# Attention and mixture-of-experts kernel: q and k parts stored once, rests taken from PSUM, a last chain in two parts, expert tiles of 256 rows

**Profile.** One profiled execution on the slowest core, in us unless ns is written; L12 is line 12 of the kernel. 1 busy time (PEld: TensorE's weight loads), 2 busy tenths in 40 slices (PEclk: granted clock), 3 DMA queues, 4 the chain that ended last, 5 costly groups with the idle time before them and its releaser, 6 DMA issues.

```text
span 933.1 us, 28140 instructions
## 1 busy us (share of the span) xinstructions
PE 871.8 (93%) x11264; PEld 499.4 (54%) x11265; DVE 787.8 (84%) x1149; ACT 683.6 (73%) x1421; POOL 248.2 (27%) x256
## 2 busy tenths in 40 slices
PE   4866999998999999999999999899999999999996
PEld 2523444443454444445444444499999944444453
DVE  7988999997999999999999999844444499998773
ACT  4700888785888888888888888855555588877873
POOL 5771000002777200000000000022222267777300
PEclk9955999998999999999999999999999999998998
DMA  9997803037825032130303123022222151111051
GB/s 206 295 383 287 131 22 71 3 71 270 221 77 124 24 73 40 34 72 4 70 5 72 31 44 70 22 67 66 65 66 65 52 116 35 33 40 48 4 141 43
DMA packets 55471, 83.08 MB, mean 89 GB/s; under 512 B 9665, under 2 KB 32742, under 8 KB 55254
## 3 DMA queue, kind: packets, MB, share of 16 engines
q1 hardware_dynamic: 45192, 52.96, 24.0%
q0 software_dynamic: 9680, 28.26, 9.2%
q10 hardware_dynamic: 490, 0.29, 0.1%
HBM read 46.55 MB, written 34.93 MB: 87 GB/s over the span
## 4 chain that ended last, share of the span: by engine, by line
PE 74%; DVE 15%; DMA 4%; SPq 3%; issue 2%; POOL 1%; ACT 1%; DVEq 0%; ACTq 0%
PE ps L1199 26%; PE ps L1150 17%; DVE row_max L926 9%; PE ps L1128 9%; PE ps L1290 7%; PE ps L1299 7%; PE ps L1113 5%; SPq L466 3%; DVE w_sb L794 1%; DMA k_dram<-attn 1%; DMA qf<-max_dram 1%; DMA max_dram<-max_rows 1%; PE ps L1219 1%; PE ps L1283 1%; PE ps L1174 1%
## 5 line engine op out<-in xcount | busy, mean ns | idle before, releaser
L673 ACT ACTIVATE work<-ps 128x512 f32<-128x512 f32 x1024 | 555.3, 595 | 124.0 <-PE ps L1113 81.0
L926 DVE TENSOR_REDUCE row_max<-ps 128x1 f32<-128x1024 f32 x512 | 612.9, 1220 | 33.3 <-PE ps L1113 23.7
L1128 PE MATMUL ps<-kf,qf 60*128 60x512 bf16 (+4 forms) x1536 | 345.3, 321 | 16.4 <-DVE attn L785 8.2
L1150 PE MATMUL ps<-qf,kf 63*128 63x512 bf16 (+4 forms) x1536 | 338.5, 311 | 9.7 <-DMA qf<-max_dram 9.2
L1199 PE MATMUL ps<-work,vg 128*32 128x256 f32 x4096 | 330.0, 394 | 3.9 <-issue 3.4
L1150 PEld LDWEIGHTS ps<-qf,kf 63*128 63x128 bf16 x1536 | 92.0, 94 | 218.6 <-ACT work L673 178.6
L1113 PE MATMUL ps<-ahead_sb,diag 64*128 64x64 f16 x2560 | 194.2, 191 | 0.0
L1113 PEld LDWEIGHTS ps<-ahead_sb,diag 64*128 64x128 f16 x2560 | 160.3, 96 | 47.5 <-issue 3.9
L601 POOL DMA_DIRECT2D slot_y<-slot_out x71 | 38.4, 541 | 399.0 <-DVE slot_out L1039 398.8
L1128 PEld LDWEIGHTS ps<-kf,qf 60*128 60x128 bf16 x1536 | 106.5, 95 | 51.1 <-DVE row_max L926 22.8
L718 ACT ACTIVATE work<-ps,bias_cols 128x128 f32<-128x128 f32 x284 | 81.2, 368 | 61.9 <-PE ps L1290 61.9
(11 more groups left out here) (155 smaller groups left out, 469.2 us busy)
## 6 DMA issues: line engine op xcount, KB each, us to landing
qf<-q_dram SPq DMA_DIRECT2D x64, 192.0 KB, 5.2
kf<-k_dram SPq DMA_DIRECT2D x32, 192.0 KB, 6.0
vg<-v_dram SPq DMA_DIRECT2D x16, 384.0 KB, 7.4
slot_x<-picked POOLq DMA_DIRECT2D x1, 4608.0 KB, 15.3
slot_in<-slot_x SPq DMA_DIRECT2D x71, 64.0 KB, 1.8
slot_y<-slot_out POOLq DMA_DIRECT2D x71, 64.0 KB, 1.8
xn<-in_L_attn_x SPq DMA_DIRECT2D x8, 512.0 KB, 6.5
w_sb<-in_L_ffn_w POOLq DMA_DIRECT2D x2, 2048.0 KB
```

Source lines behind the costliest of these rows:

```text
L673: nc.scalar.activation(probs[:, slot % 2, h], ps[:, t % T_BANKS, :], ACT.Exp).then_inc(exp_done, 1)
L926: reduce(row_max[:, r % 2, h, qt % QT:qt % QT + 1], ps[:, pair(u):pair(u) + 2, :].rearrange("p b q -> p (b q)"), AX.X, ALU.max).then_inc(s ...
L1128: i = mm(bank[:, a - first:z - first], q[:, BEFORE if past else AFTER, :], kf[rows, hg, h // 2, a:z], start=n == 0, stop=n == len(parts_of ...
L1150: i = mm(bank[:, a - first:z - first], keys, qf[rows, hg, h // 2, AFTER if past else BEFORE, a:z], start=n == 0, stop=n == len(parts_of) - ...
```

**Timings so far.**

- median of 3 runs: 934.25 us (932.6 to 937.36)
- the profiled execution: 934.83 us, span 933.1 us
- busy: PE, PEld, DVE, ACT, POOL: 93%, 54%, 84%, 73%, 27%
- the chain that ended last: PE 74%, DVE 15%, DMA 4%, SP queue 3%
- 60 to 80 us: PEclk 0.50, DMA share 1.04, 412 GB/s
- 680 to 700 us (experts): PE busy 20.00 of 20, PEld 19.94, DVE 10.14, ACT 12.00
- stores to q_dram, k_dram: the last of batch 3 issued at 74.16 us
- expert stage: first transpose at 602.74 us, next attention product at 747.57 us

**Computes.**

```python
xn = layernorm(x)
qkv = (xn @ Wqkv + bqkv).reshape(B, L, 3, 16, 8)
scores = einsum('bqhd,bkhd->bhqk', q, k) / sqrt(8) - slope[h] * abs(q_pos - k_pos)
s = einsum('bhqk,bkhd->bqhd', softmax(scores), v).reshape(B, L, D) @ Wout + bout
...
xn2 = layernorm(xn) * gamma + beta
w, idx = top_k(softmax(xn2 @ gate_w), 2); w = w / sum(w)      # cw: w at idx, 0 elsewhere
h = gelu(einsum('bld,edh->eblh', xn2, w1) + b1)
out_e = einsum('eblh,ehd->ebld', h, w2) + b2
g = silu(einsum('ble,ebld->bld', cw, out_e) + xn)
x = x + s * g
```

**Change tried.**

- Part n of q and of k is written to DRAM once (3 parts for 6 copies), and the copies are made when the features are read: 18 loads for a head group instead of 6. The columns of Wqkv are permuted on ScalarE first, and qf is laid out with the two variants outside the two heads of a row.
- ScalarE writes only the first bf16 part from PSUM; VectorE takes the rest (product + bias - first part) from PSUM in pieces of 512 columns; ScalarE makes the second part and also normalizes batch 3. GpSimd makes the third as before.
- The first maxima are no longer loaded behind a wait for all stores. Some constants are loaded later; the values' rows are 72 instead of 96 wide for a tile.
- An expert tile has 256 rows, 39 tiles instead of 71. The second layer holds w2 (copied to a tile of its own by VectorE) and moves the hidden layer, so that its result is turned: ScalarE adds b2 on its way out of PSUM, and two transposes turn it back. The input takes two transposes too.
- The last chain (copy, turn, divide, turn, project, gate, store) goes in two parts of 256 columns, with the product of bout and the gate and the sum with x made ahead.

```diff
-FEATURE_LOADS = 6
+FEATURE_LOADS = 18
...
-VG = 96
+VG = GH * VH
+SPARE = 32 - VW
 CH = H // P
-NT = (2 * B * L) // P + E
+TILE = 2 * P
+NT = (2 * B * L) // TILE + E
...
-        q_dram = nc.dram_tensor("q_dram", (B, NH, HD, len(QK_PARTS), L), BF16, kind="Internal").ap()
-        k_dram = nc.dram_tensor("k_dram", (B, NH, HD, len(QK_PARTS), L), BF16, kind="Internal").ap()
+        q_dram = nc.dram_tensor("q_dram", (B, 3, HG, 2, HD, 2, L), BF16, kind="Internal").ap()
+        k_dram = nc.dram_tensor("k_dram", (B, 3, HG, 2, HD, 2, L), BF16, kind="Internal").ap()
...
             def load_features(b, hg):
 
                 for half in range(2):
-                    rows = slice(64 * half, 64 * half + QK_ROWS)
-
-                    def of(dram):
-                        heads = dram[bass.ds(b, 1), hg * GH:(hg + 1) * GH]
-                        return heads.rearrange("o (s e) d n q -> e (d n) (o s) q", e=2)[half]
-                    for v in (AFTER, BEFORE):
-                        sp.dma_start(qf[rows, hg, :, v], of(q_dram)).then_inc(feat_in[hg], 16)
-                    sp.dma_start(kf[rows, hg], of(k_dram)).then_inc(feat_in[hg], 16)
+                    for first, count in QUERY_RUNS:
+                        rows = slice(64 * half + first * HD, 64 * half + (first + count) * HD)
+                        part = QK_PARTS[first][0]
+                        q = q_dram[bass.ds(b, 1), part, hg, half].rearrange("o d s q -> o d (s q)").broadcast_to([count, HD, 2 * L])
+                        k = k_dram[bass.ds(b, 1), 0:count, hg, half].rearrange("o n d s q -> (o n) d (s q)")
+                        for v in (AFTER, BEFORE):
+                            sp.dma_start(qf[rows, hg, v].rearrange("r s q -> r (s q)"), q).then_inc(feat_in[hg], 16)
+                        sp.dma_start(kf[rows, hg].rearrange("r s q -> r (s q)"), k).then_inc(feat_in[hg], 16)
...
-            for b in range(B):
-                k_first = a_place["k", b, 1] + 1
-                for s, n, done, count in ((0, 0, a_read, k_first), (1, 2, a_read, k_first),
-                                          (0, 1, mid_ready, 2 * b + 1), (1, 1, mid_ready, 2 * b + 2),
-                                          (0, 2, q_split, b + 1), (1, 0, k_split, b + 1)):
-                    sp.wait_ge(done, count)
-                    rows = [i for i, part in enumerate(QK_PARTS) if part[0] == n]
-                    src = parts[b][1][:, 0:len(rows)] if s else parts[b][0][:, n:n + 1].broadcast_to([P, len(rows), L])
-                    sp.dma_start((q_dram, k_dram)[s][b, :, :, rows[0]:rows[-1] + 1].rearrange("h d n q -> (h d) n q"),
-                                 src).then_inc(proj_stored[b], 16)
-                if b == 0:
-                    sp.wait_ge(proj_stored[0], 16 * STORES)
-                    for hg in range(2):
-                        load_features(0, hg)
-                    sp.wait_ge(v_stored[0], 16)
-                    for hg in range(2):
-                        load_values(0, hg)
-            for b in range(B):
-                sp.wait_ge(proj_stored[b], 16 * STORES)
-                sp.wait_ge(v_stored[b % VT], 16 * (b // VT + 1))
...
+            def store_parts(b):
+
+                k_first = 4 * (b + 1)
+                for s, n, done, count in ((0, 0, first_ready, k_first), (1, 0, first_ready, k_first),
+                                          (0, 1, mid_ready, 2 * b + 1), (1, 1, mid_ready, 2 * b + 2),
+                                          (0, 2, q_split, b + 1), (1, 2, k_split, b + 1)):
+                    sp.wait_ge(done, count)
+                    sp.dma_start((q_dram, k_dram)[s][b, n].rearrange("g e d s q -> (g e d s) q"),
+                                 parts[b][s][:, n]).then_inc(proj_stored[b], 16)
+
+            store_parts(0)
+            sp.wait_ge(proj_stored[0], 16 * STORES)
+            for hg in range(2):
+                load_features(0, hg)
+            sp.wait_ge(v_stored[0], 16)
+            for hg in range(2):
+                load_values(0, hg)
+            for b in range(1, B):
+                store_parts(b)
+            load_maxima(0, 0, 0)
+            for b in range(1, B):
+                sp.wait_ge(proj_stored[b], 16 * STORES)
+            for tile in range(VT):
+                sp.wait_ge(v_stored[tile], 16 * (B // VT))
+            load_bias_rows(slice(2, 4), rows_in)
+            for dst, src in ((diag[:, NH // 4:], slope_diag[:, NH // 4:]), (wout_sb[:], Wout),
+                             (bout_bc[:], bout.partition_broadcast(P))):
+                sp.dma_start(dst, src).then_inc(rows_in, 16)
+            load_features(0, 2)
+            load_values(0, 2)
...
+            def norm_apply(b):
+
+                act.wait_ge(shift_ready, 1 if b == 0 else 2)
+                for t, x_tile in enumerate(norm_tiles(xn, b)):
+                    last = nc.scalar.activation(x_tile, x_tile, ACT.Identity, bias=shift[:, b, t:t + 1], scale=rstd[:, b, t:t + 1])
+                last.then_inc(xn_ready[b], 1)
+
+            def middle_parts(b):
+
+                for s in range(2):
+                    act.wait_ge(rest_ready, 4 * b + 3 + s)
+                    nc.scalar.activation(parts[b][s][:, 1], qk32[:, b % 2, s], ACT.Identity).then_inc(mid_ready, 1)
+
+            norm_apply(0)
             for n, (what, b, c) in enumerate(a_fills):
                 cols, src = slice(c * HALF, (c + 1) * HALF), ps[:, n % A_BANKS, :]
                 if n == a_place["q", 0, 0]:
@@ -655,14 +721,16 @@
                 if what == "x":
                     if b >= 2 and c == 0:
                         act.wait_ge(v_ps, len(V_TILES) * (b - 1))
-                    nc.scalar.activation(xnT[b % 2][:, cols], src, ACT.Identity).then_inc(a_read, 1)
+                    nc.scalar.activation(xnT[b % 2][:, cols], src, ACT.Identity).then_inc(x_turned, 1)
+                    if c == 1 and b > 0:
+                        middle_parts(b - 1)
+                        if b in norm_after:
+                            norm_apply(norm_after[b])
                 else:
                     s = ("q", "k").index(what)
-                    bias, scale = ((bq_scaled[:, 0:1], HD ** -0.5), (bias_cols[:, rows + 1:rows + 2], 1.0))[s]
-                    if b >= 2 and c == 0:
-                        act.wait_ge((q_split, k_split)[s], b - 1)
-                    nc.scalar.activation(qk32[:, b % 2, s, cols], src, ACT.Identity, bias=bias, scale=scale)
-                    nc.scalar.activation(parts[b][s][:, 0, cols], src, ACT.Identity, bias=bias, scale=scale).then_inc(a_read, 1)
+                    bias = (bq_scaled[:, 0:1], bias_cols[:, rows + 1:rows + 2])[s]
+                    nc.scalar.activation(parts[b][s][:, 0, cols], src, ACT.Identity, bias=bias).then_inc(first_ready, 1)
+            middle_parts(B - 1)
...
+            def hidden_layer(t, i, e):
+                n = NU * t + i
+                act.wait_ge(y_ps, n + 3)
+                for c in range(CH):
+                    if c % 2 == 0:
+                        act.wait_ge(hid_ps, 2 * n + c // 2 + 5)
+                    last = nc.scalar.activation(hidden[:, i % 2, c], ps[:, 2 * (i % 2) + c // 2, c % 2 * TILE:(c % 2 + 1) * TILE],
+                                                ACT.Gelu, bias=bias_cols[:, bass.ds(e * CH + c, 1)])
+                last.then_inc(hid_ready, 1)
+
+            def slot_results(t, i, e):
+                n = NU * t + i
+                act.wait_ge(back_ps, n + 1)
+                act.wait_ge(y_ps, n + 5)
+                nc.scalar.activation(y_t[:, i % 2], ps[:, Y_BANK, 0:TILE], ACT.Identity,
+                                     bias=bias_cols[:, bass.ds(e + E * CH + 5, 1)]).then_inc(y_t_ready, 1)
+
+            def experts(t, count, last=False):
+                expert = load_experts(act, expert_regs[0:count if last else count + 1], NU * t)
+                for i in range(count):
+                    if not (last and i == count - 1):
+                        hidden_layer(t, i + 1, expert[i + 1])
+                    slot_results(t, i, expert[i])
...
-            def split(b):
-
-                for s in range(2):
-                    dve.wait_ge(a_read, a_place["qk"[s], b, 1] + 1)
-                    x = qk32[:, b % 2, s]
-                    nc.vector.tensor_tensor(x, x, parts[b][s][:, 0], ALU.subtract).then_inc(rest_ready, 1)
-                for s in range(2):
-                    dve.wait_ge(rest_ready, 2 * b + 1 + s)
-                    nc.vector.tensor_copy(parts[b][s][:, 1], qk32[:, b % 2, s]).then_inc(mid_ready, 1)
+            def norm_shift(i):
+
+                dve.wait_ge(rstd_ready, i + 1)
+                nc.vector.scalar_tensor_tensor(out=shift[:, i], in0=moments[:, i, :, 0], scalar=-1.0, in1=rstd[:, i],
+                                               op0=ALU.mult, op1=ALU.mult).then_inc(shift_ready, 1)
+
+            def rests(b):
+
+                for n, (c, s) in enumerate((c, s) for c in range(2) for s in range(2)):
```

(165 more changed lines are left out.)

186 lines of the change are left out of this document (106 added, 80 removed).

**Forecast.** TensorE was taken to bound the attention slots, left as they are, and the expert stage; 934.25 + 17 (experts) - 8 (before the first slot) - 3 (tail) = 940 us, range 930 to 949.

**Outcome.** The kernel now needs 11.2% more time.

The kernel after took 1038.61 us (median of 4, 1037.2 to 1041.11) against 933.94 us before. The ratio is 1.1117, with a 95% interval of 1.108 to 1.1155: slower by about 105 us. The forecast was 940 us, 930 to 949.

The account below looks back on a forecast made before the run.

Parts of the forecast that it names:

- before the first slot: Stretch ahead of the first attention slot: half the bytes to store, no store wait and less VectorE work bring it about 8 us earlier.
- the experts: Expert stage: 39 new tiles of 3.96 us, 154.5 us against 134.2, less 3 us at loop boundaries; net +17 us.
- the tail: Last chain after the copy at 923.25 us: two parts overlap and one VectorE step is gone, 3 us less.
- the attention slots: Slots bounded by TensorE, which the change leaves as they are; no term for them in the sum.
- some 10 us less VectorE work: Ahead of the first maxima: the splits of 2.3 to 4.3 us a batch go from VectorE.
- maxima that begin near 48 us: Before the first slot: the maxima start near 48 us instead of 54.09, limited by 18 feature loads issued one by one.
- a wait for the last store that goes: Before the first slot: the maxima's load, which waited until 86.8 us for the last store to land, no longer waits.
- holding the weights for more rows saves next to nothing: Expert stage: products are bound by moving columns and weight loads are hidden, so holding weights for 256 rows saves nothing.
- What lies around the tiles: Expert stage: the 0.96 us lost at a loop boundary falls away in part, 3 us back.

**Why the prediction was wrong.**

The prediction took the time from three places (before the first slot, the experts, the tail) and said of the attention slots that the change leaves them as they are. Its sum was +17 - 8 - 3, 940 us. The time was 1038.6 us. A slower kernel was forecast as the likelier outcome, but for the experts' sake; the stretch that made it slower stands in no term of the sum.

**The main cause of the outcome.** The features of a head group (the rows of q and k that the scores are made from) are read by new transfers: in the load of q the repeated dimension (3 or 2 copies), and in the load of k that of the parts (3 or 2), stands first in the access pattern, and such a transfer is worked off by very few DMA engines. In the trace of the changed kernel two of 16 are still busy at the end of a group's loads (DMA share 0.14, 54 GB/s). Behind them in the same queue stands the 12 KB store of the next row maxima, which have to reach DRAM and come back before TensorE can make the next scores. In 13 rounds ahead of the experts the chain of waits has this store, 5.5 to 11.8 us long, where it takes 1.4 us in an undisturbed round of the kernel before; TensorE stood still for 2.0 to 13.0 us each time and then started again at half its clock. With only the order of dimensions inside these loads turned around, for q and for k, so that they cut into 8 pieces, the changed kernel took 942.1 us instead of 1038.6: of the 97 us, 80.3 came back in the slots ahead of the experts and 13.4 before the first slot. On the kernel before, most rows of q sent in two pieces (0.14 and 52 GB/s again) took it from 934.3 to 961.4 us. Only 9.1 of these 27 us lie in the slots ahead of the experts; 18.3 come before the first slot, since the queue issues the first groups' loads more slowly and the stores behind them come later.

**The step that failed: "the attention slots, which the change leaves as they are".** The prediction put nothing at all for the slots between the first one and the experts. The matmuls are left as they are, their number in that stretch is the same, but not what they wait for. The stretch grew by 87.7 us (511.2 to 598.9): 62.6 us of it TensorE's idle time, 24.5 us its longer busy time at a mean granted clock of 0.91 instead of 0.99. The diff held the sign: from 6 loads to 18, and a `broadcast_to([count, HD, 2 * L])` in place of a pattern of 48 rows. The prediction counted the loads and priced only the first group's issue; it didn't ask on how many engines each would run, nor what else is in the same queue. The number of loads was the wrong thing to look at: 18 loads of 16 rows in the kernel before cost 1.4 us.

**Two engines and late issue work together.** What holds the store is what the few engines have left when it is issued. The changed kernel issues its loads over 12.3 us and the store 1.8 us later, and in that round it waits 9 us. In the kernel before with most rows of q on two engines but all loads issued in 7.6 us, the store comes 8 us behind the last and waits 3.1 us. The kernel before with 18 loads for a group, four of them on two engines, took 985.4 us with those four last and 969.6 us with them first; its slots ahead of the experts took 31.1 and 13.6 us more than before. A long issue did little by itself: with every load in 8 pieces the changed kernel still issues them over 12.7 us, and the store lands in 1.4 us.

**Before the first slot: 8 us less were forecast, 4.2 us more measured.** The forecast rested on some 10 us less VectorE work, on maxima that begin near 48 us, and on a wait for the last store that goes. VectorE was free only 3.4 us earlier (its last step on the values ended at 49.4 us instead of 52.8), and the first group's features landed only at 61.3 us, so that the maxima began at 62.74 us instead of 54.09. With every load in 8 pieces they began at 50.14 us and the first slot came at 82.35 us instead of 91.58, 9.2 us earlier. So the size of this term was right for loads that are spread, but less of it came from VectorE than forecast; the rest fits the wait for the last store (74.16 to 86.8 us before), which is no longer in the chain of waits.

**The experts: +17 us were forecast, +10.7 measured.** The step held, that holding the weights for more rows saves next to nothing, as the float32 products take their time by moving columns. The timeline of TensorE in the changed kernel:

```profile
779.74 0.38 PE L1444 MATMUL ps<-ident,xn 128*128 128x128 f32 x2
779.96 1.89 PE L1452 MATMUL ps<-xn,work 128*128 128x256 f32 x8
781.69 1.89 PE L1463 MATMUL ps<-work 128*128 128x256 f32 x8
783.41 0.38 PE L1472 MATMUL ps<-ident,xn 128*128 128x128 f32 x2
783.63 0.38 PE L1444 MATMUL ps<-ident,xn 128*128 128x128 f32 x2
```

Two sets of eight instructions of 256 columns start 1.73 us apart, 0.216 us for one instruction, where a set of eight of 128 columns took 0.89 us before: 1.78 us for the same columns. The prediction had taken 0.22 us for one. A tile takes 3.89 us (779.74 to 783.63) and not 3.96, 39 of them 151.7 us against 134.2. What lies around the tiles fell from 10.6 to 3.8 us, by 6.8 where 3 had been taken. TensorE, which no longer reads the numbers of the experts, is idle for 2.9 us of the stage instead of 7.2; the stops of some 1 us at every twelfth tile are gone. With every load of the features in 8 pieces the stage took 12.4 us more than before, not 10.7.

**The tail: -3 us were forecast, -2.0 measured.** From the end of the last value product to the end of the execution it was 9.9 us (923.2 to 933.1) and is 7.9 us (1029.7 to 1037.6).

**What the change is worth with the loads spread**: 942.1 us, ratio to before 1.0085 (1.0063 to 1.0107). That is near the forecast of 940 us, but in part by luck: the slots ahead of the experts, priced at nothing, and the experts were each off by some us, and the two errors cancel in part. In its profiled execution the first slot came 9.2 us earlier, the slots ahead of the experts took 7.4 us more, the experts 12.4 us more, the rest 3.4 us less; 7.2 us in sum. Where the 7.4 us come from wasn't tried; its queue still waits 55.1 us for these stores instead of 45.3, and issues four loads of maxima in a round instead of two.

**What to carry to other kernels.**

Before you price a changed DMA by its bytes or its count, read both access patterns from the slowest dimension on: an outer dimension of 2 or 3, or of 34, left transfers to very few engines here (two were busy at their end), and putting a dimension of 8 outermost took 97 us off this kernel without another change. Then ask which small transfer stands behind it on the critical path and how much is left in the queue when that one is issued. An engine that is at its limit for 500 us is not safe from a change that leaves its instructions alone; list what it waits for once in each round, and check each of those.

**What the runs showed of the hardware.**

- One DMA engine moved some 25 GB/s here: with two busy, 51 to 54 GB/s at a DMA share of 0.13 to 0.14, in rows of 4 KB as in rows of 2 KB.
- A 12 KB store from the same queue took 1.4 us in an undisturbed round and up to 11.8 us behind such loads, while the DMA share was only 0.11 over the last 8.3 us of that wait (115 to 123.3 us).
- The queue itself was held: with most of q on two engines, the last four of q's eight loads for a head group took 4.92 us to issue, where the first four took 1.62 us. Before the first slot four such loads took up to 12.60 us to issue (from 49.49 us).
- A stop of TensorE costs more than its length: behind one of 5.8 us, at 685.24 us, eight value products took 1.01 us instead of 0.57 us, at a granted clock of 0.50 (1.2 GHz). The Trainium skill, in "TensorE: Matmul & The Clock Gate", section "What's actually happening", lets the clock depend on how busy TensorE has been of late; the rows here agree, with 0.50 behind that stop and 1.00 in the kernel before from 369 to 373 us, where TensorE has no idle time.
